# Two graph layers and a transformer block on eight cores: six more score steps masked by VectorE, score columns made with the projection, orders written anew

## The chip, the cores and the metric

The kernel runs on the 8 cores of one Trainium2 chip. Each core takes 2 of the 16 samples and exchanges nothing with the others. The metric is device time in microseconds (us) of the slowest core. TensorE, VectorE, ScalarE, GpSimd and SyncE each work through a list of instructions in a fixed order and wait for each other by semaphores. The profile calls them PE (weight loads: PEld), DVE, ACT, POOL and SP.

## The reference

Per sample, `x` has 512 nodes of 128 features. A graph network (two attention layers) comes first, then a transformer block with 8 heads of 16; both are added to their input and normalised over the features.

```python
out = relu(x @ mlp1_w + mlp1_b)                  # 128 -> 256
out = elu(gat(out, None, W_fc, a_fc)) + out      # every node sees every node
out = relu(out @ mlp2_w + mlp2_b)                # 256 -> 128
out = elu(gat(out, adj, W_hand, a_hand)) + out   # neighbours only
x   = layernorm(x + relu(out))
# gat(inp, mask, W, a):
h = inp @ W; f1 = h @ a[:F]; f2 = h @ a[F:]
e = leaky_relu(f1[:, None] + f2[None, :], 0.2)   # masked where adj is 0
return elu(softmax(e) @ h)
# transformer block, 8 heads, the same adjacency as mask:
q, k, v = split(x @ w_qkv)
t = softmax(where(adj, q k^T / 4, -1e9)) @ v
y = layernorm(x + t); y = layernorm(y + relu(y @ w1 + b1) @ w2 + b2)
x = layernorm(x + y)
```

## The kernel before

Samples are numbered 0 and 1 on a core, `T = 4` tiles of 128 nodes each. There are no loops over work: each engine's program is a list of calls such as `project1(0, 2)`, written out by hand, and an engine goes on to the next call only when the last has been issued. The first number is the sample. A table, `BANK`, says which of eight PSUM banks each intermediate goes to; `released(...)` in TensorE's list waits until the bank's last reader is done.

The steps that the change touches, in order of time:

- `begin` issues 46 warm-up products (L1498) while the inputs load; `keep_busy(6, ...)` issues six more at other places. `spread_attention` and `spread_params` (L1560) spread rows of parameters over the partitions.
- `hidden1` (L1555) and `relu_out1` make the first layer. `node_scores1` (L1579) makes the two score columns f1 and f2 of the first attention, with 16 instructions of two columns per sample; `project1(s, t)` (L1587) makes h for tile t, 256 columns; `copy_h1` takes it out of PSUM on ScalarE.
- `local_max1` takes the largest f2, `rows_of_f1` transposes it, `arguments1`, `factors1` and `clamp1` make three exponential factors, `rows_of_factors1` spreads one, and `weights1` (L1055) makes the attention weights, which `attend1` (L1607) multiplies with h.
- `normalise1`, `positive1`, `elu_twice1` and `finish_gat1` apply the two elus, `transpose_gat1` and `residual0` add the residual. `hidden2`, `rows_of_f2`, `neighbour_max` (L1078), `row_terms2` (on GpSimd for sample 1, L519 on), `rows_of_terms2`, `arguments2` and `attend2` (L1653) are the second layer; `normalise2` (L1093), `finish_gat2` and `statistics` (L1200, L1204) end it.
- `project_strips` and `project_qk` make queries and keys. Those of sample 1 are split into three bf16 parts (`high_part`, `rest`, `middle_part`, `low_part`), which nine transfers issued by SyncE and three by GpSimd (`stack`) bring into `Qs` and `Ks`. `scores(1, 0)` waits for all twelve.
- Head scores: 16 steps of 128 x 1024 per sample (8 heads, two halves of the queries). `strip_scores` (L1743) makes two steps of sample 0 at once, `scores` (L1722) one of sample 1. A step in `MASKED_BY_PRODUCT` gets its mask by products of an identity with `neg_heads` ahead of its own products (L1737, L1720), and ScalarE's `exp_scores` (L770) reads PSUM. For every other step VectorE's `mask_scores` (L1270) adds the mask and writes to SBUF, and `exp_scores` reads that. Steps alternate between two pairs of PSUM banks, so a step's products wait until the step two before has been read.
- `attend_heads` (L1760) multiplies with v, `take_group`, `transpose_heads` and `normalise_heads` bring the result back; `statistics`, `scale_half`, `weight_half`, `finish_half`, `residual2`, and on GpSimd `inverse_deviation` (L550, L555) and `affine1`, are the normalisations of the block in three parts per sample (`TAIL_TILES`).

Of the kernel before, what the change touches and what calls it, by code (L numbers as in the profile page):

```python
# [12 lines left out]
P = 128  # L13
# [4 lines left out]
T = N // P  # L18
H = 256
HC = H // P  # L20
# [46 lines left out]
}  # L67

MASKED_BY_PRODUCT = ((0, 1, 2, 3, 4, 6, 8, 10, 12, 14), (1, 7, 9, 10, 13, 14, 15))
# [23 lines left out]
def gnn_kernel(nc, x, x_cols, adj_rows, adj_cols, mlp1_wc, mlp2_w, W_fc, W_hand, w_qkv, w1, w2, row_params, out):  # L93
# [5 lines left out]
    with ExitStack() as ctx:  # L99
# [47 lines left out]
        f1 = each("f1", [P, T, 2])  # L147
        h1 = each("h1", [P, T, H + 1])
# [108 lines left out]
        names = """x_loaded xT_loaded out1_made out1_ready f1_made f1_copied h1_made h1_copied local1_ready f1b_made fmax1_ready  # L257
# [197 lines left out]
        def _(pool):  # L455
# [8 lines left out]
            def set_ones():  # L464
                for s in range(SAMPLES):
                    nc.gpsimd.memset(h1[s][:, :, H:], 1.0).then_inc(ones_set, 1)
# [140 lines left out]
            row_terms2(1)  # L607
            add_bias2(0)
            query_cols(0)
# [3 lines left out]
            add_bias2(1)  # L613
# [8 lines left out]
            inverse_deviation(0, 1, 1)  # L622
            inverse_deviation(0, 1, 2)
            affine1(0, 1, 0)
            affine1(0, 1, 1)
            inverse_deviation(0, 2, 0)
            affine1(0, 2, 0)
            inverse_deviation(0, 2, 1)
            affine1(0, 2, 1)
            inverse_deviation(0, 3, 0)  # L630
            inverse_deviation(1, 1, 0)
            inverse_deviation(0, 2, 2)
            inverse_deviation(0, 3, 1)
# [7 lines left out]
            affine1(1, 2, 0)  # L641
            affine1(1, 2, 1)
            inverse_deviation(0, 3, 2)
            inverse_deviation(1, 2, 1)
            inverse_deviation(1, 2, 2)
            inverse_deviation(1, 3, 0)
# [4 lines left out]
        def _(act):  # L651
# [14 lines left out]
            def copy_h1(s, t):  # L666
                act.wait_ge(S["h1_made"][s], count("h1_made", s, T, t + 1))
                nc.scalar.copy(h1[s][:, t, 0:H], side(f"h1_{t}", s)[:, 0:H]
                               ).then_inc(S["h1_copied"][s], 1)

            def factors1(s):

                act.wait_ge(S["f1_copied"][s], count("f1_copied", s))
                act.wait_ge(S["arg1_ready"][s], count("arg1_ready", s, 3))
                for i, column, scale in ((1, 1, 1.0), (2, 1, ALPHA), (0, 0, 1.0 - ALPHA)):
                    nc.scalar.activation(fac1[s][:, :, i], f1[s][:, :, column], ACT.Exp, scale=scale,
# [134 lines left out]
            factors1(0)  # L811
            relu_out1(1, 0)
            relu_out1(1, 1)
            copy_h1(0, 0)
            keep_rows()
            copy_h1(0, 1)
            copy_h1(0, 2)
            copy_h1(0, 3)
            positive1(0, 0)
            elu_twice1(0, 0, 0)  # L820
            positive1(0, 1)
            positive1(0, 2)
            elu_twice1(0, 0, 1)
            load_tables()
            positive1(0, 3)
            elu_twice1(0, 1, 0)
            elu_twice1(0, 1, 1)
            factors1(1)
            copy_h1(1, 0)
            copy_h1(1, 1)  # L830
            copy_h1(1, 2)
            relu_out2(0)
            copy_h1(1, 3)
# [4 lines left out]
            positive1(1, 0)  # L838
            low_branch2(0, 2)
            positive1(1, 1)  # L840
# [3 lines left out]
            elu_twice1(1, 0, 1)  # L844
            exp_att2(0, 1)
            exp_att2(0, 2)
            exp_att2(0, 3)
# [1228 lines left out]
```

## Time and profile before

| what | value |
|---|---|
| median of 3 runs | 140.04 us (140.01 to 140.62) |
| the profiled execution's own time | 139.74 us |
| its span, first to last instruction, slowest core | 137.9 us (cores: 136.5 to 137.9) |
| TensorE, weight loads, VectorE | 120.2, 83.3 and 99.8 us busy |
| ScalarE, GpSimd | 78.7 and 50.4 us busy |

Times in the profile count from the start of the span, so they don't hold the 1.8 us around it. Busy shares are averages over the whole span. The chain of waits follows the work that ended last backwards, at each step to what released it.

### The profile page before, as it was taken

The numbers are of one execution on the slowest core, as the hardware profiler recorded it, in microseconds if no ns is written. First come the engines' busy times: TensorE is split into PE (matmuls) and PEld (weight loads), VectorE is DVE, ScalarE is ACT, GpSimd is POOL, SyncE is SP. The second block draws the span as 40 slices with busy tenths as digits, with TensorE's granted clock in tenths as the row PEclk, the third lists the DMA queues.
The fourth block names the chain that finished last, engine by engine and source line by source line (L and its number), as shares of the span: only waits on it lengthen the run. The fifth ranks groups of instructions, "written<-read, shape, count | busy, mean of one in ns | idle before, by whom it ended". The sixth has DMA issues, their size and how long they took to land.

```text
span 137.9 us, 2774 instructions; the slowest of 8 cores (136.5 to 137.9 us)
## 1 busy us (share of the span) xinstructions
PE 120.2 (87%) x969; PEld 83.3 (60%) x969; DVE 99.8 (72%) x295; ACT 78.7 (57%) x140; POOL 50.4 (37%) x98
## 2 busy tenths in 40 slices
PE   7999999999999977778999899996899999975600
PEld 7748778995888963654675354653565758544400
DVE  1052698279979678988844865977589799898882
ACT  3120912934249972319877689977499789722300
POOL 7930000300006430499100250312220752798982
PEclk9999999999999999999999999999999999999555
DMA  3999810000000000000000000574000000010002
GB/s 74 264 289 284 269 39 5 2 0 0 5 0 2 0 0 0 5 0 0 2 0 5 2 5 0 152 209 104 0 5 0 0 0 5 0 38 0 19 21 76
DMA packets 4449, 6.49 MB, mean 47 GB/s; under 512 B 497, under 2 KB 3441, under 8 KB 4178
## 3 DMA queue, kind: packets, MB, share of 16 engines
q1 hardware_dynamic: 3874, 5.51, 14.0%
q10 hardware_dynamic: 416, 0.40, 1.2%
q0 software_dynamic: 144, 0.39, 0.9%
q8 instruction: 8, 0.13, 0.4%
q14 instruction: 7, 0.06, 0.2%
HBM read 4.20 MB, written 0.52 MB: 34 GB/s over the span
## 4 chain that ended last, share of the span: by engine, by line
PE 48%; DVE 15%; POOL 10%; ACT 8%; issue 8%; SPq 4%; DMA 3%; POOLq 1%; DVEq 0%; ACTq 0%
PE side L1607 6%; PE side L1760 5%; SPq L395 4%; PE sc L1722 4%; PE side L1653 4%; PE sc L1498 4%; ACT probs L770 4%; DMA Qs<-att 3%; PE sc L1607 3%; POOL rstd L555 2%; PE sc L1579 2%; PE sc L1743 2%; PE side L1512 2%; DVE att L1055 2%; PE side L1555 2%
## 5 line engine op out<-in xcount | busy, mean ns | idle before, releaser
L1270 DVE TENSOR_TENSOR probs<-sc,neg_heads 128x1024 f32<-128x1024 f32 x15 | 18.1, 1222 | 5.1 <-PE sc L1743 2.9
L770 ACT ACTIVATE probs<-sc 128x1024 f32<-128x1024 f32 x17 | 17.0, 1020 | 3.0 <-PE sc L1743 2.6
L770 ACT ACTIVATE probs<-probs 128x1024 f32<-128x1024 f32 x15 | 15.7, 1057 | 3.7 <-DVE probs L1270 3.7
L1760 PE MATMUL side<-probs,v 128*32 128x256 f32 x224 | 15.0, 385 | 0.0
L555 POOL TENSOR_TENSOR rstd<-var,minus_half 128x1 f32<-128x1 f32 (+2 forms) x20 | 13.6, 679 | 1.6
L550 POOL TENSOR_SCALAR var<-mv 128x1 f32<-128x1 f32 (+2 forms) x20 | 4.9, 245 | 24.1 <-DVE mv L1204 23.8
L1722 PE MATMUL sc<-Qs,Ks 99*128 99x256 bf16 x64 | 11.9, 274 | 1.8 <-DMA Qs<-att 1.5
L500 POOL TENSOR_TENSOR pos<-pos,neg 128x512 f32<-128x512 f32 x3 | 4.0, 1344 | 20.6 <-ACT neg L692 20.6
L540 POOL TENSOR_TENSOR low<-low,neg_T 128x512 f32<-128x512 f32 x4 | 4.6, 1161 | 14.6 <-DVE low L1087 14.5
L1607 PE MATMUL side<-h,att 128*128 128x257 f32 x40 | 9.7, 381 | 0.0
L1760 PEld LDWEIGHTS side<-probs,v 128*32 128x32 f32 x224 | 5.8, 109 | 5.9 <-issue 2.8
L1743 PE MATMUL sc<-Qf,Kf 17*128 17x256 f32 x128 | 9.2, 400 | 0.2 <-ACT probs L770 0.2
L1653 PE MATMUL side<-h,att 128*128 128x129 f32 x64 | 8.8, 284 | 0.2
L1653 PEld LDWEIGHTS side<-h,att 128*128 128x128 f32 x64 | 7.8, 191 | 1.7 <-issue 0.8
L1722 PEld LDWEIGHTS sc<-Qs,Ks 99*128 99x128 bf16 x64 | 5.7, 98 | 5.2 <-DMA Qs<-att 1.9
L1607 PEld LDWEIGHTS side<-h,att 128*128 128x128 f32 x40 | 7.4, 190 | 1.3 <-issue 0.4
L1743 PEld LDWEIGHTS sc<-Qf,Kf 17*128 17x128 f32 x128 | 5.8, 184 | 3.9 <-issue 2.5
L707 ACT ACTIVATE low<-side,f2s 128x512 f32<-128x512 f32 x8 | 5.1, 687 | 4.8 <-PE side L1512 4.8
L1204 DVE BATCH_NORM_AGGREGATE mv<-stat 128x2 f32<-128x6 f32 x32 | 4.7, 172 | 3.2
L1720 PE MATMUL sc<-neg_heads,ident_bf 128*128 128x256 bf16 x28 | 6.6, 274 | 0.0
L1498 PE MATMUL sc<-warm_bf 128*128 128x128 bf16 x52 | 5.1, 286 | 1.7 <-DVE warm_bf L949 1.0
L1055 DVE TENSOR_SCALAR att<-side,fac 128x512 f32<-128x512 f32 x8 | 6.1, 805 | 0.5 <-PE side L1512 0.4
(251 smaller groups left out, 280.4 us busy)
## 6 DMA issues: line engine op xcount, KB each, us to landing
probs<-in_adj_cols_dram SPq DMA_DIRECT2D x1, 1024.0 KB, 8.9
probs<-in_adj_rows_dram SPq DMA_DIRECT2D x1, 1024.0 KB, 12.1
Qs<-att SPq DMA_DIRECT2D x5, 128.0 KB, 3.7
xT<-in_x_cols_dram SPq DMA_DIRECT2D x2, 256.0 KB, 5.0
x_nat<-in_x_dram SPq DMA_DIRECT2D x2, 256.0 KB, 11.7
Ks<-att SPq DMA_DIRECT2D x4, 128.0 KB, 2.7
Wqkv<-in_L_gnn_w_qkv_dram SPq DMA_DIRECT2D x1, 320.0 KB, 11.4
Wfc<-in_L_gnn_W_fc_dram ACTq DMA_DIRECT2D x1, 256.0 KB, 5.3
```

Source lines behind the costliest of these rows:

```text
L395: sp.dma_start(dst[r:KP:len(terms), :, :], qk_parts[s][:, i, part, :]).then_inc(S["stacked"][s], 16)
L555: nc.gpsimd.tensor_tensor(rstd[i][s][:, t], var[i][s][:, t], minus_half[:, t], ALU.pow).then_inc(made, 1)
L770: nc.scalar.activation(dst, src, ACT.Exp, scale=SCALE).then_inc(S["probs_ready"][s], 1)
L1055: nc.vector.tensor_scalar(att[s][:, j, :], side("R_rows", s), fac1[s][:, j, 1:2], fac1[s][:, j, 2:3], ALU.mult, ALU.max).then_inc(S["att1_ ...
L1270: nc.vector.tensor_tensor(kept, made, masks, ALU.add).then_inc(S["masked_ready"][s], 1)
L1498: nc.tensor.matmul(dst[:, 0:P], warm_bf[:, :], warm_bf[:, :], start=True, stop=True)
L1607: last = nc.tensor.matmul(side(f"gat1_{t}", s)[:, 0:H + 1], att[s][:, j, t * P:(t + 1) * P], h1[s][:, j, :], start=(j == 0), stop=(j == T ...
L1653: last = nc.tensor.matmul(side(f"gat2_{i}", s)[:, k * (C + 1):(k + 1) * (C + 1)], att[s][:, j, t * P:(t + 1) * P], h2[s][:, j, 2:], start= ...
L1720: nc.tensor.matmul(dst[:, j, :], ident_bf[:, :], neg_heads[:, j, queries], start=True, stop=False)
L1722: last = nc.tensor.matmul(dst[:, j, :], Ks[s][:, g * GH + e, j * P:(j + 1) * P], Qs[s][:, g * GH + e, queries], start=not on_tensor(s, k), ...
L1743: last = nc.tensor.matmul(sc[e // 2][:, e % 2, n * HN:(n + 1) * HN], Kf[s][rows, g, j * P:(j + 1) * P], Qf[s][rows, g, queries], start=not ...
L1760: last = nc.tensor.matmul(side(f"acc_{u}", s)[e * STRIP:(e + 1) * STRIP, 0:HN], v[s][:, j, g, e, :], probs[:, u % 2, e, j * HN:(j + 1) * H ...
```

## The change

Six steps leave `MASKED_BY_PRODUCT`: 4, 8, 12 and 14 of sample 0, and 9 and 13 of sample 1; VectorE gets six more calls of `mask_scores`. `node_scores1` goes: `project1` makes 258 columns, the two scores ahead of h, `h1` holds them, and `copy_h1` copies all 258. `local_max1` then waits for all four copies. Four calls `keep_busy(6, ...)` stand at new places in TensorE's list and two behind the last heads are gone. `BANK` and the lists of all engines but SyncE are written anew.

```diff
-MASKED_BY_PRODUCT = ((0, 1, 2, 3, 4, 6, 8, 10, 12, 14), (1, 7, 9, 10, 13, 14, 15))
+MASKED_BY_PRODUCT = ((0, 1, 2, 3, 6, 10), (1, 7, 10, 14, 15))
...
-        f1 = each("f1", [P, T, 2])
-        h1 = each("h1", [P, T, H + 1])
+        h1 = each("h1", [P, T, 2 + H + 1])
...
             def local_max1(s):
-                made = side("f1", s)[:, 0:2 * T].rearrange("p (t c) -> p t c", c=2)
-                dve.wait_ge(S["f1_made"][s], count("f1_made", s))
-                nc.vector.reduce_max(local1[s][:, :], made[:, :, 1], AX_X).then_inc(S["local1_ready"][s], 1)
-                nc.vector.tensor_copy(f1[s][:, :, :], made).then_inc(S["f1_copied"][s], 1)
+                dve.wait_ge(S["h1_copied"][s], count("h1_copied", s, T))
+                nc.vector.reduce_max(local1[s][:, :], h1[s][:, :, 1], AX_X).then_inc(S["local1_ready"][s], 1)
...
-            def node_scores1(s):
-
+            def project1(s, t):
                 pe.wait_ge(prep, PREP_FC)
                 pe.wait_ge(S["out1_ready"][s], count("out1_ready", s, HC))
-                for t in range(T):
-                    for k in range(HC):
-                        last = nc.tensor.matmul(side("f1", s)[:, 2 * t:2 * t + 2], out1[s][:, k, t * P:(t + 1) * P],
-                                                Wfc[:, k, 0:2], start=(k == 0), stop=(k == HC - 1))
-                last.then_inc(S["f1_made"][s], 1)
...
-                    last = nc.tensor.matmul(side(f"h1_{t}", s)[:, 0:H], out1[s][:, k, t * P:(t + 1) * P],
-                                            Wfc[:, k, 2:], start=(k == 0), stop=(k == HC - 1))
+                    last = nc.tensor.matmul(side(f"h1_{t}", s)[:, 0:2 + H], out1[s][:, k, t * P:(t + 1) * P],
+                                            Wfc[:, k, :], start=(k == 0), stop=(k == HC - 1))
```

Three places show how the lists move. The first is the start of TensorE's list, up to the first attention of sample 0 (`xT,W` is the first layer, `probs,ones_row` a spread of parameters, `Wfc,out_0` a projection of sample 0, `fac_0` its factors). Before:

```order
L1555 MATMUL side<-xT,W 128x512
L1560 MATMUL sc<-probs,ones_row 128x512
L1555 MATMUL side<-xT,W 128x512 x2
L1555 MATMUL sc<-xT,W 128x512
L1579 MATMUL sc<-Wfc,out_0 128x2 x8
L1587 MATMUL side<-Wfc,out_0 128x256 x2
L1593 MATMUL side<-ident,local_0 128x128
L1587 MATMUL sc<-Wfc,out_0 128x256 x2
L1560 MATMUL side<-probs,ones_row 128x512
L1560 MATMUL sc<-probs,ones_row 128x256
L1560 MATMUL sc<-probs,ones_row 128x128
L1512 MATMUL side<-ident,fac_0 128x128 x4
```

Now, from the six warm-up products on:

```order
L1501 MATMUL side<-warm_bf 128x128 x6
L1563 MATMUL side<-probs,ones_row 128x512
L1558 MATMUL sc<-xT,W 128x512 x3
L1580 MATMUL sc<-Wfc,out_0 128x258 x2
L1580 MATMUL side<-Wfc,out_0 128x258 x2
...
L1558 MATMUL sc<-xT,W 128x512
L1586 MATMUL side<-ident,local_0 128x128
L1563 MATMUL sc<-probs,ones_row 128x512
L1563 MATMUL sc<-probs,ones_row 128x256
L1563 MATMUL sc<-probs,ones_row 128x128
L1580 MATMUL side<-Wfc,out_1 128x258 x2
L1515 MATMUL sc<-ident,fac_0 128x128 x4
```

All four projections of sample 0 now stand ahead of the transposed maximum (`local_0`), and a projection of sample 1 ahead of the factors.

The second place is VectorE's list in the head steps of sample 0, from sample 1's last statistics on (`probs<-sc,neg_heads` is a masked step, `x_1` the scaling of sample 1's second half, `xT` its masked queries, `low` and `att` the parts of the split). Before:

```order
L1204 BN_AGGR mv_1<-stat_1 128x2 x2
L1270 TENSOR_TENSOR probs<-sc,neg_heads 128x2x512
L1211 TENSOR_SCALAR x_1<-x_nat,mv_1,rstd_1 128x128 x2
L1270 TENSOR_TENSOR probs<-sc,neg_heads 128x2x512
L1122 TENSOR_TENSOR xT<-out_1,occupied_b 128x512
L1270 TENSOR_TENSOR probs<-sc,neg_heads 128x2x512
L1240 TENSOR_TENSOR low<-side,att 128x512
L1245 CAST att<-low 128x512
L1240 TENSOR_TENSOR low<-side,att 128x512
```

Now:

```order
L1201 BN_AGGR mv_1<-stat_1 128x2 x2
L1267 TENSOR_TENSOR probs<-sc,neg_heads 128x2x512 x2
L1208 TENSOR_SCALAR x_1<-x_nat,mv_1,rstd_1 128x128 x2
L1267 TENSOR_TENSOR probs<-sc,neg_heads 128x2x512
L1119 TENSOR_TENSOR xT<-out_1,occupied_b 128x512
L1267 TENSOR_TENSOR probs<-sc,neg_heads 128x2x512 x2
L1237 TENSOR_TENSOR low<-side,att 128x512 x2
L1242 CAST att<-low 128x512
```

One more masked step stands ahead of the scaling, and one more ahead of the split.

The third place is the end of TensorE's list (`oT` is the heads' result, `y1n` the normalised sum, `y1T,M` and `M,y1T` the two products of the feed-forward). Before:

```order
L1512 MATMUL side<-ident,oT 128x128 x2
L1512 MATMUL sc<-ident,y1n 128x128 x2
L1512 MATMUL sc<-ident,oT 128x128 x2
L1778 MATMUL sc<-y1T,M 128x256
L1498 MATMUL side<-warm_bf 128x128 x12
L1784 MATMUL sc<-M,y1T 128x128 x2
```

Now:

```order
L1515 MATMUL side<-ident,oT 128x128 x2
L1515 MATMUL side<-ident,y1n 128x128 x2
L1515 MATMUL sc<-ident,oT 128x128 x2
L1771 MATMUL side<-y1T,M 128x256
L1777 MATMUL side<-M,y1T 128x128 x2
```

The twelve warm-up products between the two are gone.

## Rows read from the trace of the kernel before

**Rows 1.** The page's engine shares: busy us, share of the span, instructions.

```profile
PE 120.2 (87%) x969; PEld 83.3 (60%) x969; DVE 99.8 (72%) x295; ACT 78.7 (57%) x140; POOL 50.4 (37%) x98
```

**Rows 2.** Stretches: length, busy us of each engine, granted clock, DMA share, GB/s.

```profile
17.90:31.20 13.30, 13.30 (x90) 11.99 (x90) 9.42 (x32) 5.82 (x15) 1.26 (x1) 1.00 0.02 6
31.20:53.10 21.90, 20.93 (x116) 16.17 (x114) 19.04 (x56) 13.37 (x29) 5.09 (x4) 1.00 0.01 1
...
78.40:97.00 18.60, 16.90 (x191) 8.90 (x192) 13.44 (x23) 15.66 (x20) 5.68 (x10) 1.00 0.32 88
97.00:116.30 19.30, 18.99 (x202) 12.64 (x203) 16.40 (x36) 15.81 (x23) 6.88 (x15) 1.00 0.01 2
...
124.60:137.90 13.30, 3.75 (x19) 2.52 (x16) 9.49 (x40) 1.63 (x5) 9.56 (x22) 0.62 0.10 30
```

**Rows 3.** The chain of waits, first attention: start us, us, what.

```profile
0.98 4.59 PE sc L1498 x46
...
10.31 1.68 PE sc L1579 x16
...
13.07 0.86 PE sc L1587 x4
13.94 1.05 PE side L1560 x2
14.99 0.65 PE sc L1560 x4
...
25.13 1.68 PE sc L1579 x16
...
27.89 0.38 PE side L1544 x16
```

**Rows 4.** VectorE's timeline, first attention: start us, us, instruction, idle before it.

```profile
12.10 0.16 DVE L1033 TENSOR_REDUCE local<-sc 128x1 f32<-128x4 f32 x1 [2.68 <-PE sc L1579]
...
14.52 0.17 DVE L1049 TENSOR_SCALAR fac<-fac 128x4 f32<-128x4 f32 x1 [0.81 <-ACT fac L676]
...
16.26 1.53 DVE L1055 TENSOR_SCALAR att<-side,fac 128x512 f32<-128x512 f32 x2 [0.45 <-PE side L1512]
...
28.45 0.68 DVE L1128 TENSOR_TENSOR pos<-pos,neg 128x512 f32<-128x512 f32 x1
...
35.26 0.69 DVE L1078 CUSTOM_DVE_ANT_0 low<-sc,neg_nat 128x512 f32<-128x512 f32 x1
```

**Rows 5.** VectorE's timeline, second attention of sample 1 and head steps.

```profile
73.20 0.17 DVE L1093 RECIPROCAL rz<-side 128x2 f32<-128x2 f32 x1 [1.16 <-PE side L1653]
...
77.34 0.45 DVE L1200 BATCH_NORM_STATS2 stat<-x_nat 128x6 f32<-128x128 f32 x2
77.94 0.25 DVE L1204 BATCH_NORM_AGGREGATE mv<-stat 128x2 f32<-128x6 f32 x2
...
101.61 4.62 DVE L1270 TENSOR_TENSOR probs<-sc,neg_heads 128x1024 f32<-128x1024 f32 x4 [0.32 <-PE sc L1722]
```

**Rows 6.** The chain of waits from sample 1's row terms to GpSimd's tail.

```profile
58.10 0.21 POOL s L519
...
79.63 0.59 PE sc L1737 x2
...
86.10 0.67 SPq L395
...
92.30 4.64 DMA Qs<-att
...
98.92 0.11 PE sc L1720
...
115.00 0.61 DVE attn L1233 x2
...
124.80 0.23 POOL var L550
```

**Rows 7.** TensorE's timeline, the last products of the heads.

```profile
119.81 1.93 PE L1760 MATMUL sc<-probs,v 128*32 128x256 f32 x32
```

More of the change, by code:

```diff
@@ L49 @@
 BANK = {
[17 rows of a table removed]
[16 rows of a table added]
+    ("rows", 0): 2, ("a_hand", 0): 3,
 }
-MASKED_BY_PRODUCT = ((0, 1, 2, 3, 4, 6, 8, 10, 12, 14), (1, 7, 9, 10, 13, 14, 15))
+MASKED_BY_PRODUCT = ((0, 1, 2, 3, 6, 10), (1, 7, 10, 14, 15))
 IN_STRIPS = (0,)
@@ L818, in _ @@
             copy_h1(0, 3)
+            relu_out1(1, 1)
+            factors1(0)
+            copy_h1(1, 0)
+            copy_h1(1, 1)
+            keep_rows()
             positive1(0, 0)
+            copy_h1(1, 2)
             elu_twice1(0, 0, 0)
             positive1(0, 1)
+            elu_twice1(0, 0, 1)
             positive1(0, 2)
-            elu_twice1(0, 0, 1)
-            load_tables()
             positive1(0, 3)
+            copy_h1(1, 3)
             elu_twice1(0, 1, 0)
@@ L843, in _ @@
             exp_att2(0, 0)
-            elu_twice1(1, 0, 1)
+            positive1(1, 0)
+            positive1(1, 1)
             exp_att2(0, 1)
@@ L866, in _ @@
             low_branch2(1, 3)
-            copy_v(0)
+            keep_keys(0, 0)
+            load_tables()
             exp_att2(1, 0)
@@ L1324, in _ @@
             set_constants()
+            prepare_fc()
+            column_masks()
+            local_max1(0)
             strip_rows()
-            prepare_fc()
-            local_max1(0)
             arguments1(0)
             clamp1(0)
-            column_masks()
+            row_masks()
             weights1(0, 0)
@@ L1335, in _ @@
             weights1(0, 3)
-            row_masks()
+            row_flags()
+            prepare_heads()
+            unmask_empty_rows()
             normalise1(0, 0)
-            prepare_heads()
             normalise1(0, 1)
@@ L1396, in _ @@
             keep_queries(0, 1)
-            load_range()
+            row_maxima(0)
             normalise2(1, 0)
-            row_maxima(0)
             finish_gat2(1, 0, 0)
             finish_gat2(1, 0, 1)
+            finish_gat2(1, 0, 2)
             normalise2(1, 1)
+            statistics(1, 0, 0)
             finish_gat2(1, 1, 0)
             finish_gat2(1, 1, 1)
-            finish_gat2(1, 0, 2)
             finish_gat2(1, 1, 2)
-            statistics(1, 0, 0)
             statistics(1, 0, 1)
+            mask_scores(0, 4)
             mask_scores(0, 5)
@@ L1412, in _ @@
             query_cols(1)
+            mask_scores(0, 8)
             mask_scores(0, 9)
             rest(1, 1)
+            rest(1, 0)
             middle_part(1, 1)
-            rest(1, 0)
             mask_scores(0, 11)
@@ L1465, in _ @@
             add_heads(1, 1)
+            add_heads(1, 2)
             statistics(1, 1, 1)
-            add_heads(1, 2)
+            weight_half(0, 2)
             statistics(1, 1, 2)
@@ L1477, in _ @@
             residual2(1, 1)
+            statistics(1, 3, 0)
             statistics(1, 2, 1)
             residual2(1, 2)
+            scale_half(0, 3, 1)
+            statistics(1, 2, 2)
+            scale_half(0, 3, 2)
             weight_half(1, 1)
-            statistics(1, 2, 2)
-            statistics(1, 3, 0)
             weight_half(1, 2)
             finish_half(1, 1)
-            scale_half(0, 3, 2)
             statistics(1, 3, 1)
@@ L1607, in attend1 @@
                     last = nc.tensor.matmul(side(f"gat1_{t}", s)[:, 0:H + 1], att[s][:, j, t * P:(t + 1) * P],
-                                            h1[s][:, j, :], start=(j == 0), stop=(j == T - 1))
+                                            h1[s][:, j, 2:], start=(j == 0), stop=(j == T - 1))
                 if h:
@@ L1972, in _ @@
             scores(1, 3)
-            released("oT_ready", 0, 4, 3)
+            released("oT_ready", 0, 4, 4)
             transpose_y1(0, 0)
-            released("oT_ready", 0, 4, 4)
-            transpose_heads(0, 2)
+            scores(1, 4)
             transpose_heads(0, 3)
-            scores(1, 4)
             scores(1, 5)
@@ L1985, in _ @@
             scores(1, 8)
-            released("attn_ready", 0, 4, 4)
-            released("rzh_ready", 0, 4, 4)
-            feed_out(0, 0)
             scores(1, 9)
-            transpose_heads(1, 0)
-            scores(1, 10)
-            released("y2_ready", 0, 3, 1)
-            attend_heads(1, 1, 0)
-            scores(1, 11)
-            transpose_y1(0, 1)
-            attend_heads(1, 1, 1)
+            released("oT_ready", 1, 4, 1)
+            transpose_y1(0, 1)
+            attend_heads(1, 1, 0)
+            scores(1, 10)
+            scores(1, 11)
+            released("y1T_copied", 0, 3, 2)
+            transpose_y1(0, 2)
+            attend_heads(1, 1, 1)
+            transpose_heads(1, 0)
             scores(1, 12)
+            released("y1T_copied", 0, 3, 3)
             feed_hidden(0, 1)
-            released("oT_ready", 1, 4, 2)
-            transpose_y1(0, 2)
             scores(1, 13)
+            released("attn_ready", 1, 4, 1)
+            released("rzh_ready", 1, 4, 1)
+            feed_hidden(0, 2)
+            attend_heads(1, 2, 0)
+            released("hid_ready", 0, 3, 3)
             transpose_heads(1, 1)
@@ L2004, in _ @@
             scores(1, 14)
+            scores(1, 15)
             released("y2_ready", 0, 3, 2)
-            feed_hidden(0, 2)
-            released("attn_ready", 1, 4, 2)
-            released("rzh_ready", 1, 4, 2)
-            attend_heads(1, 2, 0)
-            scores(1, 15)
-            released("probs_ready", 1, 16, 15)
             feed_out(0, 2)
```

271 lines of the change are left out of this document (123 added, 148 removed), and 33 rows, old and new, of the table BANK.

## The prediction

> **What bounds the kernel now.** I read the page's engine shares first, then the stretches, then the chain of waits, then the timeline of each engine where the change moves work. TensorE is busy for 87% of the span and VectorE for 72% [rows 1], but those are averages over stages with different limits, so the stretches decide [rows 2]. From 17.9 to 31.2 us TensorE has no idle time at all. From 31.2 to 53.1 it has 1 us and VectorE 2.9. From 78.4 to 97.0 VectorE is idle 5.2 us of 18.6, TensorE 1.7. From 97.0 to 116.3 TensorE is idle 0.3 us of 19.3 and VectorE 2.9. From 124.6 the chain runs on GpSimd.
>
> The chain shows two hand-overs that matter more than any busy share. TensorE stands still until 96.98, until the last transfer of sample 1's split queries has landed, 4.64 us after its issue; ahead of it SyncE issues nine of them in a row from 86.10 [rows 6]. From 115.00 on the chain is VectorE alone, and GpSimd takes it over at 124.80 [rows 6]. So work taken from TensorE pays only before 53 us and between 97 and 115 us, and work given to VectorE costs wherever VectorE has no idle time left.
>
> **The masks.** Steps 4, 8, 12, 14 of sample 0 lose two products of 512 columns each; one pair holds TensorE 0.59 us [rows 6]. Steps 9 and 13 of sample 1 lose four of 256 columns, 0.11 us each, 0.44 together [rows 6]. TensorE saves 4 x 0.59 + 2 x 0.44 = 3.2 us. VectorE takes six additions; four in a row last 4.62 us, so each holds it 1.14, together 6.9 us [rows 5]. ScalarE's exponentials stay as they are, with VectorE's sums as their input. In sample 0's steps VectorE gets 4 x 1.14 = 4.6 us into 5.2 us of idle time: it fits, with 0.6 left. In the next stretch it gets 2 x 1.14, and the statistics for sample 0's first half (0.85 us, as from 77.34 to 78.19 [rows 5]), which before lay ahead of 97 and now stands behind the first mask: 3.1 us into 2.9. It is all but full, and 0.2 us sticks out.
>
> **The score columns.** Before, 16 narrow products of 1.68 us per sample give the two score columns [rows 3], and VectorE copies them out. After, they ride along with the projection, 258 columns for 256: 3.4 us less on TensorE and nothing in return. But the columns now come only with all four projections and their four copies. Before, sample 0's maximum is taken at 12.10 and its factors are clamped at 14.69, 2.6 us later, while TensorE spreads the parameters until 15.64 [rows 3, 4]; the weights start at 16.26. After: six more warm-up products at 4.59/46 = 0.1 each, the spread row and three first-layer products put the first projection at about 9.8; four at 0.87 (0.86 in the row) end at 13.3, the last copy at 13.7, the last first-layer product at 14.2, and only then the maximum goes over TensorE. With the 2.6 us of before the factors are clamped by 16.4. But the parameters (1.05 + 0.65 = 1.7 us) and one projection of sample 1 stand ahead of them on TensorE, which has to wait for the last relu (15.0): 15.0 + 1.7 + 0.87 is 17.6, and four transposes later the weights start at about 18.0, **1.8 us later**.
>
> TensorE is not idle meanwhile: it has projections of sample 1 brought forward. The end of sample 0's first attention follows by counting: 25.13 before [rows 3], plus 0.6 (six warm-ups), less 1.68, plus three projections (3 x 0.87) and the row counts (0.38) [rows 3]: 27.0, **1.9 us later**. From there normalising, relu, two exponentials and the addition are the chain; before, the addition waited at 28.45 behind sample 1's maxima [rows 4], now not, which wins 0.7. Then six warm-ups stand between the residual and the next layer (0.5). The neighbour maxima of sample 0, at 35.26 before [rows 4], start at about 36.5: **1.2 late**. Sample 1's second layer, whose weights are then complete at the old time, is 0.9 late at 53. The reordered stretch behind it gives back more: the spread of the occupied rows stands ahead of the projection, not between its halves, so sample 1's row terms start at 58.6 for 58.10 [rows 6]; two of the strip products and the copy of v stand behind sample 1's row products, and the second half of its aggregation is normalised at 73.5 for 73.20 [rows 5], **0.3 late**. An error of 0.7 either way sits in this part, since it is a long chain of short steps.
>
> **Sample 1 to its heads.** VectorE now puts statistics of the first half into the wait for ScalarE, so the second half's end is at about 77.3 for 78.2 [rows 5]: 0.9 us won. The masks of steps 4 and 5 (2.3 us) then stand ahead of the second half's scaling, and ScalarE finishes two exponentials ahead of the copy of x1T; the projections end at 86.1, where they did. Behind them the masks of steps 8 and 9 stand ahead of the split, whose last part comes 0.4 later. SyncE's nine issues (86.10 to 92.9) still end last, so the first scores of sample 1 start at 97.0, as before, with 0.5 either way.
>
> **The rest.** VectorE's next 19 us are the sum above: +0.2, less 0.4 because the two normalisations of sample 0's second half fill its waits; TensorE's end of the heads comes 0.4 earlier, at 121.2 for 121.7 [rows 7]. GpSimd's tail starts at 124.5 for 124.80. On GpSimd it holds the same twenty deviations and additions, in another order. One deviation (about 0.85) moves behind another and the last statistics wait 0.2 for it, so 0.1 to 0.3 is left of the 0.3 to 0.5. The twelve warm-ups behind the last heads are gone; before they lay beside ScalarE's relu, so they go at nothing. But the granted clock, 1.00 in every stretch before, is 0.62 on average over the last 13.3 us [rows 2]: it falls to the lower of its two levels about 3.2 us into it (3.2 x 1 + 10.1 x 0.5 = 8.25 = 0.62 x 13.3). Without the warm-ups it may fall sooner. TensorE has 3.75 us of work in that stretch, and if a third of it lies before the fall (my guess), that third would take twice as long: bounds 0 and 1.2. I take 0, since sample 1's products still run until 124 and most of this work lies beside GpSimd's queue.
>
> No transfer is added or taken away. On GpSimd the bias addition of sample 1 moves from ahead of the three transfers that it issues for the split to behind them; they waited for VectorE's parts before, so this wins nothing. The projections now wait for the copies two places ahead of them, which at 0.4 us behind a product of 0.87 are done in time.
>
> **A rule against the change.** TensorE's weight loads fill 60% of the span, VectorE 72% [rows 1]. The Trainium skill, "Perfetto Trace Analysis", section "Identifying the Most-Contended Engine", holds that matmul busy time is a poor measure, weight-load time a fair one, and that the fullest engine is to be relieved. By it VectorE is the engine not to load, and the change comes out slower, as in rival C below. The trace agrees with it for the stretch behind 115; from 97 to 116.3 TensorE has less idle time than VectorE [rows 2].
>
> **Sum.** Late at 73: +0.3. Won in the statistics: -0.9. Lost to the masks ahead of the copies and the split: +0.6. VectorE's heads: -0.2. Tail: 0. Together -0.2 us against the profiled execution's own 139.74 (span 137.9 and 1.8 around it); that lies 0.3 under the median of the runs, 140.04. I give 139.5.
>
> **Rivals.**
> A (0.40), the forecast: what TensorE saves is spent by the longer way to the factors and by VectorE; 138.9 to 140.6, mostly within 0.5% (0.7 us, about what a measurement of this kernel can tell from no change).
> B (0.22), the 0.9 us won at sample 1's statistics is kept: x1T's copy comes before the exponential, the split ends sooner and the first scores start at 96.1. For it: those issues are all that TensorE waits for at 96.98. Against: masks 4, 5, 8 and 9 lie ahead. 139.74 - 1.3 = 138.4; if also the last of these transfers lands 0.7 sooner than its 4.64 (my choice; it is the longest of its kind), 137.7.
> D (0.15), the 0.4 us won at the end of the heads and 0.5 of TensorE's 0.9 in sample 1's steps reach GpSimd's tail: 138.9. For it: TensorE is the chain up to 115. Against: behind that VectorE is.
> C (0.13), slower: VectorE is the bound from 97. It decides once VectorE's usable idle time there is under 1.7 of the 2.9 us (an engine in order cannot use every gap): 3.1 less 1.7 is 1.4 us that pushes the chain at 115, so 141.1.
> E (0.10), slower: the 0.9 us of delay at 53 is not given back: row terms, strips and split all later, 139.74 + 0.9 + 0.6 = 141.2.
> That the change does less than it says is excluded: the order shows the products gone.
>
> **Numbers.** B and D (0.37) are faster by over 0.5%, A (0.40) within, C and E (0.23) slower. The range for 8 in 10 goes from B's lower end, 137.7, to just over E's, 141.4; A's own is 138.9 to 140.6.
>
> **What would show it.** First weights of sample 0 at 18.0; last first-attention product of sample 0 at 27.0; neighbour maxima at 36.5; row terms of sample 1 at 58.6; statistics at 77.3; first scores at 97.0, waiting for a transfer; VectorE without idle time from 78.4 to 124; last head product at 121.2. The forecast is wrong if the first scores start under 96.3 or over 97.8, or if VectorE stands idle over 2 us between 97 and 116.

## The result, and the profile after

The changed kernel takes **143.55 us** (median of four runs, 143.44 to 143.70) against 140.02 for the kernel before: 1.0243 times as long, 95% interval 1.0197 to 1.0290, or 3.4 us more. The forecast was 139.5, its range ended at 141.4. The profiled execution took 143.44, with a span of 141.6 for 137.9.

In some of the comparisons below one die was disturbed; such runs are left out, and where one time or none was left, no ratio is given. A ratio times 140 us is the difference that is quoted.

The profiled page after, engine shares, granted clock in 40 slices, and the chain by engine (before: [rows 1]):

```profile
PE 119.3 (84%) x927; PEld 80.9 (57%) x927; DVE 106.9 (75%) x299; ACT 79.0 (56%) x140; POOL 49.6 (35%) x98
PEclk9999999999999999968999999999999999997555
PE 38%; DVE 32%; issue 11%; ACT 9%; POOL 8%; POOLq 1%; DVEq 0%; ACTq 0%
```

VectorE has 7.1 us more. TensorE has 0.9 less; on core 4, whose clock held up to the tail, it has 2.5 less than the same core before (117.4 for 119.9). The clock row shows a dip at slices 18 and 19, which no core showed before. Stretches of the same core (columns as in [rows 2]):

```profile
60.00:66.00 6.00, 5.56 (x29) 4.29 (x30) 3.00 (x10) 1.63 (x3) 4.99 (x11) 0.72 0.01 3
...
78.40:97.00 18.60, 15.33 (x188) 7.83 (x180) 15.37 (x24) 12.35 (x18) 3.50 (x7) 1.00 0.26 72
97.00:116.30 19.30, 18.10 (x194) 11.01 (x194) 18.11 (x38) 17.35 (x22) 8.84 (x17) 1.00 0.07 16
```

From 97.0 to 116.3 VectorE's idle time fell from 2.9 to 1.2 us, and TensorE's rose from 0.3 to 1.2 [rows 2]: TensorE lost work and got idle time for it. The chain of waits agrees (start us, us, what). Where [rows 6] had transfers and products, there are now ScalarE's scaling and VectorE's additions:

```profile
82.27 0.89 ACT x L785 x2
...
95.69 1.23 DVE probs L1267
...
99.40 2.34 DVE probs L1267 x2
...
117.67 2.35 DVE probs L1267 x2
```

The time is that of the slowest of eight cores, and these differ more than before (136.5 to 137.9 then). Two of them now (span, mean granted clock):

```profile
core 3: 141.6 us, clock 0.945
core 4: 139.7 us, clock 0.957
```

The forecast's steps beside what these two cores show, in us from the start of the span:

| step | before | forecast | core 4 | core 3 |
|---|---|---|---|---|
| first projection | - | 9.8 | 9.66 | 10.55 |
| sample 0's maximum | 12.10 | 13.8 | 13.8 | 14.72 |
| first weights | 16.26 | 18.0 | 18.3 | 19.23 |
| neighbour maxima | 35.26 | 36.5 | 36.7 | 37.56 |
| sample 1's row terms | 58.10 | 58.6 | 59.2 | 60.07 |
| sample 1's second half normalised | 73.20 | 73.5 | 74.1 | 76.1 |
| statistics of sample 1, end | 78.2 | 77.3 | 78.2 | 80.2 |
| first scores of sample 1 | 96.98 | 97.0 | 97.6 | 99.63 |
| last head product, end | 121.7 | 121.2 | 122.9 | 124.9 |

Core 4 kept to the forecast within 0.4 us up to 37 us, was 0.6 late at 74 and 1.7 late at the last head product; core 3 was 0.8 late at the first projection already and lost more at 60.

The forecast has the first scores of sample 1 wait for a transfer. Now they wait for VectorE's mask instead, on all eight cores. And before they waited for the transfer on core 5 alone, the slowest, from which I read the rows; on the other seven the last thing they waited for was ScalarE's exponential. TensorE's timeline, core 5 and core 4 before, core 4 now:

```profile
96.98 0.61 PE L1722 MATMUL sc<-Qs,Ks 99*128 99x256 bf16 x4 [1.47 <-DMA Qs<-att]
...
96.21 0.60 PE L1722 MATMUL sc<-Qs,Ks 99*128 99x256 bf16 x4 [0.23 <-ACT probs L770]
...
97.61 0.60 PE L1715 MATMUL sc<-Qs,Ks 99*128 99x256 bf16 x4 [0.17 <-DVE probs L1267]
```

**Where core 3 was late at the start.** TensorE's timeline, core 3:

```profile
0.98 5.09 PE L1501 MATMUL sc<-warm_bf 128*128 128x128 bf16 x46 [0.98 <-DVE warm_bf L948]
5.87 0.85 PE L1501 MATMUL side<-warm_bf 128*128 128x128 bf16 x6
...
7.70 2.84 PE L1558 MATMUL sc<-xT,W 128*128 128x512 f32 x6
```

The same on core 4:

```profile
0.98 4.50 PE L1501 MATMUL sc<-warm_bf 128*128 128x128 bf16 x46 [0.98 <-DVE warm_bf L948]
5.33 0.50 PE L1501 MATMUL side<-warm_bf 128*128 128x128 bf16 x6
...
6.80 2.84 PE L1558 MATMUL sc<-xT,W 128*128 128x512 f32 x6
```

The same 46 products took 5.09 or 4.50 us, and the six added ones 0.85 or 0.50. The granted clock reads 1.00 there on both cores, so the profile doesn't show why. I had priced them from one core (4.59 [rows 3]); in the kernel before, too, they took 4.44 to 5.09 us.

**Where it was late at 60.** Core 3 (one microsecond each; the clock is the third figure from the end):

```profile
62.00:63.00 1.00, 1.00 (x3) 0.52 (x3) 0.93 (x3) 0.02 (x1) 0.92 (x3) 0.50 0.00 0
63.00:64.00 1.00, 1.00 (x3) 0.25 (x2) 0.00 (x0) 0.00 (x0) 1.00 (x2) 0.50 0.00 0
```

Core 2 in the same microseconds:

```profile
62.00:63.00 1.00, 0.87 (x3) 0.30 (x2) 0.97 (x3) 0.10 (x1) 0.92 (x3) 1.00 0.00 0
63.00:64.00 1.00, 0.99 (x8) 0.75 (x8) 0.04 (x1) 0.06 (x1) 1.00 (x2) 1.00 0.00 0
```

On cores 1 and 3 the granted clock fell to the lower level (1.2 for 2.4 GHz) at about 61 us, on cores 0 and 5 at about 18; on the other four it held up to the tail. Ahead of the later fall, from 53.1 to 60, core 3's TensorE had been busy 4.97 us of 6.9, with no wait longer than 0.9; core 2's, whose clock held, 4.98.

### The profile page after: what moved, and what is told of

The parts are those of the page before. It is cut to its first block, busy times and chain, and to the rows that moved or that the text cites. A ratio compares the mean times of both kernels' runs of the same rounds, so it can differ in the third digit from the quotient of the medians.

```text
span 141.6 us, 2683 instructions; the slowest of 8 cores (139.7 to 141.6 us)
## 1 busy us (share of the span) xinstructions
PE 119.3 (84%) x927; PEld 80.9 (57%) x927; DVE 106.9 (75%) x299; ACT 79.0 (56%) x140; POOL 49.6 (35%) x98
## 4 chain that ended last, share of the span: by engine, by line
PE 38%; DVE 32%; issue 11%; ACT 9%; POOL 8%; POOLq 1%; DVEq 0%; ACTq 0%
DVE probs L1267 10%; PE sc L1501 4%; PE sc L1736 4%; DVE stat L1197 4%; PE side L1600 4%; PE sc L1600 4%; PE side L1580 3%; PE sc L1558 3%; PE side L1646 2%; DVE y1n L1208 2%; DVE mv L1201 2%; PE sc L1580 2%; POOL low L539 2%; PE side L1633 2%; DVE attn L1230 2%
## 5 line engine op out<-in xcount | busy, mean ns | idle before, releaser
L1267 DVE TENSOR_TENSOR probs<-sc,neg_heads 128x1024 f32<-128x1024 f32 x21 | 24.8, 1217 | 3.2 <-PE sc L1736 3.2
L769 ACT ACTIVATE probs<-probs 128x1024 f32<-128x1024 f32 x21 | 21.8, 1057 | 0.9 <-DVE probs L1267 0.5
L769 ACT ACTIVATE probs<-sc 128x1024 f32<-128x1024 f32 x11 | 10.9, 1018 | 0.0
L1600 PE MATMUL sc<-h,att 128*128 128x257 f32 x40 | 9.3, 380 | 0.0
L1646 PEld LDWEIGHTS side<-h,att 128*128 128x128 f32 x64 | 8.0, 191 | 2.0 <-ACT att L712 1.0
L1600 PEld LDWEIGHTS sc<-h,att 128*128 128x128 f32 x40 | 7.4, 190 | 1.0
L1084 DVE SCALAR_TENSOR_TENSOR low<-side,h,low 128x512 f32<-128x512 f32 x8 | 5.5, 744 | 3.2 <-ACT low L706 3.2
L1501 PE MATMUL sc<-warm_bf 128*128 128x128 bf16 x58 | 6.1, 294 | 1.7 <-DVE warm_bf L948 1.0
L956 DVE CUSTOM_DVE_ANT_0 probs<-side,Wfc 128x256 f32<-128x256 f32 x4 | 1.7, 424 | 6.8 <-PE side L1563 6.7
L1501 PEld LDWEIGHTS sc<-warm_bf 128*128 128x128 bf16 x58 | 5.5, 139 | 2.1 <-DVE warm_bf L948 1.0
```

The source lines that it names most:

```text
L769: nc.scalar.activation(dst, src, ACT.Exp, scale=SCALE).then_inc(S["probs_ready"][s], 1)
L1267: nc.vector.tensor_tensor(kept, made, masks, ALU.add).then_inc(S["masked_ready"][s], 1)
L1501: nc.tensor.matmul(dst[:, 0:P], warm_bf[:, :], warm_bf[:, :], start=True, stop=True)
L1600: last = nc.tensor.matmul(side(f"gat1_{t}", s)[:, 0:H + 1], att[s][:, j, t * P:(t + 1) * P], h1[s][:, j, 2:], start=(j == 0), stop=(j == T ...
L1646: last = nc.tensor.matmul(side(f"gat2_{i}", s)[:, k * (C + 1):(k + 1) * (C + 1)], att[s][:, j, t * P:(t + 1) * P], h2[s][:, j, 2:], start= ...
```

## The experiments

Two accounts stood against each other: that the six additions are the loss ("masks", the forecast's rival C made larger), and that the early part and the clock are ("early part", "clock", the forecast's rival E).

### The masks alone, and the rest alone

```diff
 # masks_only: the kernel before, with
-MASKED_BY_PRODUCT = ((0, 1, 2, 3, 4, 6, 8, 10, 12, 14), (1, 7, 9, 10, 13, 14, 15))
+MASKED_BY_PRODUCT = ((0, 1, 2, 3, 6, 10), (1, 7, 10, 14, 15))
+            mask_scores(0, 4)   # ahead of (0, 5); likewise (0, 8), (0, 12), (0, 14)
+            mask_scores(1, 9)   # behind (1, 8); likewise (1, 13)
```

> The kernel before with the six masks given to VectorE, each ahead of or behind its neighbouring mask as in the change, and nothing else. Theory "masks" (VectorE, without idle time from about 80 us on, is the bound, and the six additions push the end): on the two cores of the changed kernel whose clock holds, the heads end about 2 us later than before and the tail 0.5 more, of which about 0.8 comes from before 78 us; so 1.5 to 2.5 us above the kernel before, 141.5 to 142.5. Rival "early part" (what is lost is lost on the way to the factors and in the clock, and handed on): 139.7 to 140.7, no change that can be told.

Measured: 144.36 (143.95 to 144.42), ratio 1.0281 (1.0194 to 1.0367), +3.9 us, more than the whole change. VectorE's timeline of the slowest core shows how:

```profile
79.52 2.36 DVE L1270 TENSOR_TENSOR probs<-sc,neg_heads 128x1024 f32<-128x1024 f32 x2 [0.36 <-PE sc L1749]
81.80 0.59 DVE L1211 TENSOR_SCALAR x<-x_nat,mv,rstd 128x128 f32<-128x128 f32 x2
...
86.11 2.36 DVE L1270 TENSOR_TENSOR probs<-sc,neg_heads 128x1024 f32<-128x1024 f32 x2
88.93 0.69 DVE L1240 TENSOR_TENSOR low<-side,att 128x512 f32<-128x512 f32 x1 [0.47 <-ACT att L739]
...
93.27 2.35 DVE L1270 TENSOR_TENSOR probs<-sc,neg_heads 128x1024 f32<-128x1024 f32 x2
```

An added mask stands straight in front of one that was there, and what the other engines wait for (scaling, split, next mask) comes behind both. Its stretches:

```profile
78.40:97.00 18.60, 16.18 (x188) 9.06 (x192) 15.25 (x26) 13.41 (x18) 5.19 (x9) 1.00 0.30 85
97.00:116.30 19.30, 16.68 (x187) 9.62 (x179) 17.06 (x35) 15.09 (x19) 5.71 (x13) 1.00 0.01 4
```

TensorE, with less to do, is idle 2.6 us of the second stretch (0.3 before [rows 2]), while VectorE still has 2.2 us of idle time.

> The changed kernel with the six masks back on TensorE's products (the six calls taken out of VectorE's order, the table of steps as before). "Masks": 1.5 to 2 us below the changed kernel, 141.5 to 142. "Early part": 143.0 to 143.6, as the changed kernel; TensorE's 3.2 us of products fit into the time in which it waits for the exponentials.

Measured: no time that can be compared (its lowest was 152.5). In that run the clock fell on every core, and each took 146.5 us or more, so both expectations missed. The changed order without the masks is tried again, behind the early half of before, in late_order_only below.

### Is it VectorE's time, or the place in the chain?

masks_sample0 and masks_sample1 are masks_only with the first four or the last two masks. fillers keeps all masks on TensorE and puts at the six places an addition whose sum nobody reads:

```diff
+            def filler():
+                nc.vector.tensor_tensor(pos1[0][:, :, :], neg1[0][:, :, :],
+                                        neg_heads[:, 0:2, :].rearrange("p a (b c) -> p (a b) c", c=H), ALU.add)
```

> The kernel before with four of the six masks given to VectorE, those of sample 0's steps 4, 8, 12 and 14. All six cost 4.0 to 4.4 us there. Theory "time" (what counts is VectorE's time, wherever it is spent behind 78 us): four sixths of it, 142.5 to 143. Rival "idle time" (the forecast's sum: 4.6 us fit into the 5.2 us that VectorE stands idle between 78 and 97 us): 139.8 to 140.6.

Measured: 142.82 (142.37 to 143.00), ratio 1.0192 (1.0121 to 1.0263), +2.7. Some of it may be the clock, which fell at about 30 us on three cores of its profile; these took 141.0 to 141.2 us, the other five 140.0 to 140.5.

> The kernel before with two of the six masks given to VectorE, those of sample 1's steps 9 and 13. Theory "time": two sixths of 4.0 to 4.4, 141.2 to 141.6. Rival "idle time" (2.3 us into 2.9): 139.8 to 140.4. If this kernel takes most of the 4 us, the additions matter only where VectorE is the chain, behind 97 us.

Measured: 142.13, ratio 1.0152 (1.0092 to 1.0213), +2.1: above both expectations.

> The kernel before with six additions of 128x1024 on VectorE that nobody waits for, at the six places where the masks would stand; the masks themselves stay on TensorE. Theory "time": VectorE's queue alone makes the delay, so as with the six masks, 143.4 to 144.5. Rival "link" (the cost is that a step's exponential and its score banks now wait for an addition behind the scores, 1.2 us a step): the fillers cost less than half of it, 140.3 to 142.

Measured: 143.01 (142.69 to 143.20), ratio 1.0209 (1.0139 to 1.0279), +2.9: between the two expectations, about three quarters of what the masks cost, though TensorE keeps its products and no exponential waits for the fillers. So VectorE's queue alone makes a large part of the delay. Its timeline, core 0 (L1273 is the filler):

```profile
94.95 1.22 DVE L1273 TENSOR_TENSOR pos<-neg,neg_heads 128x1024 f32<-128x1024 f32 x1
96.08 1.22 DVE L1270 TENSOR_TENSOR probs<-sc,neg_heads 128x1024 f32<-128x1024 f32 x1
97.21 0.48 DVE L1200 BATCH_NORM_STATS2 stat<-attn 128x6 f32<-128x128 f32 x2
```

No idle time is shown at any of the three: the mask behind the filler starts when the filler ends. Four and two masks cost 2.7 and 2.1: the first four, which I had called free, cost time too.

The other direction is no gain either. late_products gives two masks more to TensorE:

```diff
-MASKED_BY_PRODUCT = (..., (1, 7, 9, 10, 13, 14, 15))
+MASKED_BY_PRODUCT = (..., (1, 7, 9, 10, 11, 12, 13, 14, 15))
-            mask_scores(1, 11)
-            mask_scores(1, 12)
```

> The kernel before with two masks more on TensorE: steps 11 and 12 of sample 1, the last but one that VectorE has. TensorE gets 2 x 0.44 us, VectorE loses 2.3. Theory "time" (VectorE already bounds the end of the heads before the change): 0.5 to 1.5 us faster, 138.5 to 139.5. Rival (up to 115 us TensorE is the chain, and a product step holds its score banks until its exponential): the same or up to 0.9 slower, 140 to 140.9.

Measured: 141.01, ratio 1.0082 (1.0017 to 1.0147), +1.1: my theory "time" misses here, the rival holds. In its profile TensorE has no room left while VectorE stands idle for more than half of the stretch:

```profile
110.00:116.30 6.30, 6.21 (x68) 4.06 (x65) 2.83 (x13) 5.31 (x10) 3.13 (x7) 1.00 0.01 3
```

The traces show where each kernel pays, apart from how a core started. The table has, in us, the time from the end of sample 1's statistics to its first scores, and from there to the last head product. Most cores of a profile agree within 0.1; the exceptions are named.

| kernel | statistics to first scores | first scores to last head product |
|---|---|---|
| before | 17.6 (core 5: 18.8) | 24.8 |
| changed | 19.4 | 25.3 |
| masks_only | 19.2 | 27.5 |
| masks_sample0 | 19.2 | 25.7 |
| masks_sample1 | 17.6 (core 7: 18.9) | 26.6 |
| fillers | 18.2 (cores 5, 6: 19.3, 18.9) | 26.9 (26.6) |
| late_products | 17.6 (core 5: 18.0) | 26.1 |

Four masks cost 1.6 us ahead of the first scores and 0.9 behind them, the other two 1.8, all behind. The fillers cost 0.6 and 2.1 where the six masks cost 1.6 and 2.7: behind the first scores it is mostly VectorE's queue, ahead of them mostly something that comes with the masks themselves. That it is the exponentials waiting for the additions is likely, but not shown.

### The clock

kept_busy is the changed kernel with products in three of TensorE's waits; kept_busy_again is the same file:

```diff
             rows_of_f1(0)
+            keep_busy(6, side("R_rows", 1))
...
+            keep_busy(6, side("kf_0", 0))
             rows_of_f2(1)
...
+            keep_busy(6, side("kf_0", 0))
             transpose_x1(0, 0)
```

> The changed kernel with six more warm-up products at each of three places where TensorE waits: behind the spread of sample 0's maximum (15 us), ahead of the row products of sample 1's second layer (55 us) and ahead of the first transposes of x (59 us). Theory "clock" (in the changed kernel the granted clock fell on cores 0 and 5 at 18 us and on cores 1 and 3 at 61 us, and the slowest core sets the time): no core under full clock before 124 us, slowest core 0.8 to 1.2 us sooner, 142.3 to 142.7. Rival (half-speed products lie beside other waits, so the clock is not what the end waits for): 143.2 to 143.8.

> The changed kernel with the three times six warm-ups in TensorE's waits once more, for an interval. Theory "clock": 142.4 to 142.8, no core under full clock before 124 us; the rival (the first two clean times were chance): 143.3 to 143.8.

Measured: 142.48 and 142.72; again 142.52 to 142.63 (four runs), ratio 1.0133 (1.0071 to 1.0195), against 143.44 to 143.70 for the change: 0.9 us less. The traces price a fall: from the first projection to the end of sample 1's statistics the changed kernel takes 68.5 us on the four cores whose clock held, 69.7 with the fall at 61 and 70.1 with the one at 18. The falls at 61 us are gone on every core of both profiles. One at 18 us still came, in the second profile on cores 1 and 4. Core 1 there:

```profile
15.00:24.00 9.00, 9.00 (x50) 7.25 (x49) 5.81 (x16) 2.08 (x8) 0.00 (x0) 0.81 0.23 83
57.00:66.00 9.00, 7.77 (x56) 5.56 (x54) 6.69 (x21) 3.77 (x8) 6.59 (x14) 1.00 0.01 2
```

That core had started its first layer at 6.4, the others at up to 7.8, so the early fall only brought it level with them (spans 140.7 and up to 140.7), and it cost the kernel little.

> As kept_busy, but without the six warm-ups that the change puts ahead of the first spread row. If they lie on the way to the factors, as counted (they took 0.5 to 0.85 us): 0.4 to 0.8 below kept_busy, 141.8 to 142.2. Rival (the clock rises later without them, or the first layer's data are not there sooner, or a delay of 0.5 is taken up on the way): 142.3 to 142.8.

Measured: one time, 142.62, as the rival has it. Six cores of its profile end at 139.0 to 140.1, those of kept_busy at 139.8 to 140.7, some 0.7 sooner, as expected (the other two ran at a lower clock throughout). So it stays open.

### The two halves, and the order

new_early and new_late cut the change behind the statistics of sample 1's first half (TensorE: behind sample 1's projections); on one side of the cut every engine has the changed order, on the other that of before. late_order_only is new_late without the six masks.

> Half of the change: every engine follows the changed kernel's order up to the statistics of sample 1's first half and its last projections (score columns with the projection, six warm-ups at the start, everything up to about 80 us), and from there the kernel before, masks included; score banks behind the cut renamed. Theory "two parts" (the early part costs 1.1 us on a core whose clock holds, as read at 73 us, and about 1 more where the clock falls; masks and late order cost the other 1.5): 141 to 142.3. Rival "all late" (the early delay is taken up behind 73 us, as the forecast had it, and the whole loss is the masks'): 139.6 to 140.5.

Measured: one time, 145.2, outside both expectations. From sample 1's statistics to its first scores it takes 20.0 us on two cores and 21.5 on the six others, whose clock fell there, for 17.6 before. So it lost time at the seam of the two orders and does not show the early half; early_only takes the order at that place back (18.4 us there on most cores) and has the products that keep the clock from falling at 61:

```diff
-            normalise(1, 0, 0)
             exp_scores(0, 4)
             exp_scores(0, 5)
+            normalise(1, 0, 0)
```

> The early half of the change alone, with ScalarE's scaling and TensorE's transposes of sample 1's x back behind the exponentials of steps 4 and 5 and the third head product, as before, and with the three times six warm-ups that held the clock. Theory "two parts" (0.8 to 1.1 us late at 73 us on every core, and nothing takes it up): 140.6 to 141.4. Rival "taken up": 139.7 to 140.3. If it stays near 145, the scaling was not what spoiled the early half.

Measured: 141.02 to 141.85 (six runs), ratio 1.0079 (1.0042 to 1.0117), +1.1. The early delay is not taken up. No clock fell at 61 us in its profile; one did at 18, on core 7.

> The other half: the kernel before up to the same cut, and from there the changed kernel's order with the six masks on VectorE; score banks behind the cut renamed. "Two parts": 141.2 to 142. "All late": 142.5 to 143.6. If the order behind the cut makes room for the masks, this comes out well under the 144.36 of the six masks in the order of before.

Measured: 142.12 (142.00 to 142.28), ratio 1.0102 (1.0052 to 1.0152), +1.4 (0.7 to 2.1). The same six masks cost 3.9 in the order of before. Its two stretches take 19.0 and 25.3 us.

> The kernel before up to the cut, and from there the changed kernel's order, but with the six masks on TensorE as before. With the masks this half took 142.1. Theory "order fits the masks" (the changed order only makes sense where VectorE frees the score banks; without the masks it is no better than the order of before): 139.8 to 141.5. Rival "order is better by itself" (the 2.2 us that it gives back with the masks it also gives without them): 137.8 to 139.3, faster than both kernels.

Measured: 146.68, ratio 1.0443 (1.0383 to 1.0503), +6.2: outside both expectations. Some of it is the clock, which fell between 90 and 100 us on the slowest core of its profile (144.8 us); but the seven cores where it held took 142.0 to 142.5, for 136.5 to 137.9 before. Without the masks the changed order is far worse than the old one. ScalarE's timeline, core 0:

```profile
92.18 0.35 ACT L866 COPY oT<-side 128x256 f32<-128x256 f32 x1
95.23 0.37 ACT L866 COPY oT<-side 128x256 f32<-128x256 f32 x1 [2.70 <-PE side L1847]
95.50 1.03 ACT L857 ACTIVATE probs<-sc 128x1024 f32<-128x1024 f32 x1
```

And TensorE's:

```profile
94.10 1.07 PE L1847 MATMUL side<-probs,v 128*32 128x256 f32 x16
96.68 0.59 PE L1824 MATMUL sc<-neg_heads,ident_bf 128*128 128x512 bf16 x2 [1.51 <-ACT probs L857]
```

ScalarE's copy of the heads waits 2.70 us for TensorE, an exponential that reads the scores where TensorE put them stands behind the copy, and TensorE then waits 1.51 us for that exponential. Where VectorE masks, its sum goes elsewhere and TensorE can go on. So masks and order go together: of four combinations (140.0 with neither, 144.4 masks alone, 146.7 order alone, 142.1 both) neither change is good for the other's old partner.

### Statistics, scaling and tail

statistics_early moves VectorE's statistics of sample 1's first half, and the column half that they need, ahead as the change does, in the kernel before.

> The kernel before with VectorE's order of the change in one place alone: the second column half of the first normalisation and the statistics of sample 1's first half come ahead of the second normalisation. Forecast's term: statistics end 0.9 us sooner and nothing spends it, so the first scores of sample 1 start at about 96.1 for 96.98 and the time is 0.5 to 0.9 lower, 139.1 to 139.5. Rival (the exponential on ScalarE or the queued transfers take it up): 139.8 to 140.3.

Measured: ratio 0.9992 (0.9947 to 1.0036). ScalarE's timeline, core 6:

```profile
78.36 1.02 ACT L770 ACTIVATE probs<-sc 128x1024 f32<-128x1024 f32 x1 [1.27 <-PE sc L1743]
79.61 1.06 ACT L770 ACTIVATE probs<-probs 128x1024 f32<-128x1024 f32 x1 [0.24 <-DVE probs L1270]
80.58 0.86 ACT L786 ACTIVATE x<-x_nat,offset,rstd 128x128 f32<-128x128 f32 x2
```

The statistics end 0.8 us sooner there than on core 6 before (77.2), and then ScalarE's half of the scaling still starts at 80.6 (80.5 before), behind two exponentials. On six of its cores 18.4 us lie between the statistics and the first scores, for 17.6 before: what was won is gone there. The change also moves that scaling ahead of them. In its profile ScalarE then waits with both behind it:

```profile
82.27 0.88 ACT L785 ACTIVATE x<-x_nat,offset,rstd 128x128 f32<-128x128 f32 x2 [2.19 <-POOL offset L558]
```

scaling_back is kept_busy with that move taken back (as in early_only).

> kept_busy (the changed kernel with the clock held, 142.6) with ScalarE's scaling of sample 1's first half back behind the exponentials of steps 4 and 5, and TensorE's two groups of transposes of that x back behind the third head product. Theory "spent by the scaling" (ScalarE waits 2.2 us for the scaling with two exponentials behind it, and that uses up what the statistics won): 0.4 to 1 us faster, 141.6 to 142.2. Rival (the exponentials have room, since VectorE's masks have freed the score banks): 142.3 to 143, no change or slower.

Measured: 143.24 (143.10 to 143.36), ratio 1.0237 (1.0217 to 1.0257), 0.6 us slower than kept_busy: my theory falls. The wait of 2.19 us looks expensive and is worth having: without it the first scores come 19.9 us after the statistics, with it 19.4.

tail_twelve is kept_busy with the twelve warm-ups ahead of sample 1's first output product.

> kept_busy with twelve warm-up products ahead of sample 1's first output product, about where the kernel before has them. Forecast's term (they go at nothing): 142.4 to 142.8. Rival (they held the clock for the first of the tail's products, and without them the tail is 0.3 to 0.6 longer): 141.9 to 142.3.

Measured: 142.44 to 142.81 (four runs), ratio 1.0191 (1.0163 to 1.0219): no difference from kept_busy. That they go at nothing was right.

## Why the prediction was wrong

**The step that failed** is in the masks: "VectorE gets 4 x 1.14 = 4.6 us into 5.2 us of idle time: it fits, with 0.6 left", and its second half, "it is all but full, and 0.2 us sticks out". I priced the additions well (a single one takes 1.22 us before and after, in a row 1.14 to 1.18) and set them against sums of idle time. An idle time of an engine that works in order is a wait for something, in front of an instruction that others wait for. The six additions were put elsewhere, in front of other masks, and pushed what was behind them. In place of +0.6 - 0.2 the runs show +3.9 (2.7 to 5.1) for the masks in the old order, and +1.4 (0.7 to 2.1) together with the changed order. Rival C named this mechanism with the right sign and put it behind 97 us. There it holds: the two masks of masks_sample1, 2.3 us of work, push the end of the heads by 1.8. But masks_sample0 shows that the first stretch paid 1.6 as well.

The sum also started from the wrong core. That the first scores start at 96.98, when the last transfer has landed, held on core 5 alone; there one of SyncE's nine issues took 1.69 us and the scores came 1.2 us later behind the statistics than on the other seven cores. Counted from core 5, this stretch grew by 0.6 us, against the others by 1.8. That its forecast time (77.3 to 97.0, 19.7 us) lies close to the measured 19.4 is luck, since the wait at its end is another.

**The early part.** "The reordered stretch behind it gives back more" failed: I had 0.3 us left at 73, core 4 was 0.9 late there and core 3 2.9, and early_only shows +1.1 (0.6 to 1.6) in the end, without a fall at 61. The count of products itself held to 0.4 us on core 4 up to the neighbour maxima. From there the delay was not given back, as rival E has it. C and E stood as alternatives of 141.1 and 141.2; both came true together, and no rival reached 143.55.

**The clock** had a term for the tail alone, taken as 0; that was right (tail_twelve). I had no term for a fall in the middle: 0.9 us, and no row of before called for one, since its clock was 1.00 in every stretch ahead of the tail.

**The 0.9 us won at the statistics** was no gain by itself: statistics_early shows the scaling still behind ScalarE's exponentials. I had looked at the engine that finished, not at the queue of the one that was to take over.

On the slowest cores (5 before, 3 now) the span grew by 3.7 us: 2.0 up to the end of sample 1's statistics, where I had forecast 0.9 less, 0.6 from there to the first scores, 0.5 to the last head product, where I had 0.6 less, and 0.5 to the end. Of the 2.9 that the statistics came later than forecast, core 4 shows 0.9; core 3 started 0.9 later than core 4, and the fall of the clock took 1.1.

The experiments give 1.1 + 1.4 + 0.9 = 3.4 us, which is the 3.4 measured. The sum is no closer than its parts: against 140.0, the median of before in most comparisons, new_late is 2.1 slower (in its own comparison that median was 140.56), and kept_busy, which should be the two halves (2.5), is +1.9 (1.0 to 2.7) in that comparison, while tail_twelve, with about the same time, is +2.7 (2.3 to 3.1) in another.

The rule weighed in the prediction, from the Trainium skill ("Perfetto Trace Analysis", section "Identifying the Most-Contended Engine"), gave the right sign: loading the fullest engine, VectorE, cost time. The trace bears it out with fillers, and limits it with late_products: relieving VectorE cost 1.1 us too, where TensorE had 0.1 us of 6.3 left.

## What to carry to other kernels

Don't set new work against the sum of an engine's idle time; find the place in its queue, see what stands behind, and ask who waits for that. Here, where three engines hand work round in order and each is over 80% busy (97.0 to 116.3 us), a step moved either way between two of them cost time, and an order made for one division of the work was worse than useless for another. Where the slowest of several cores sets the time, read a wait and price a step on all of them: the wait that the slowest one shows may be its own.

## What was not expected of the hardware

The granted clock fell without a wait of TensorE longer than 0.9 us, on some cores of a run and not on others that ran the same program: from 57 to 66 us it averaged 0.81 on two of eight cores of the changed kernel, and 1.00 on all eight cores in each of five profiles with six more products in each of two waits of that stretch. new_late, whose first 78 us are the kernel before, had a fall at about 30 us on cores 1, 3 and 5, which ended about 1 us later than four of the five cores whose clock held there:

```profile
core 3: 140.2 us, clock 0.952
core 4: 139.0 us, clock 0.960
```

The 46 warm-up products at the start took 4.23 to 5.09 us over the cores of one run.
